# Attention in 64x64 matmuls by fours, denominators from exponentials added in pairs, and an earlier folding of W

**Profile.** The page is one execution under the profiler, slowest core; times in us unless marked ns, Lnnn a source line. Parts: engine busy times, 40 slices in busy tenths (PEclk is TensorE's granted clock), DMA queues, the critical chain, the costliest instruction groups (busy, mean ns, idle before and its releaser), DMA issues.

```text
span 763.3 us, 15603 instructions; the slowest of 8 cores (759.6 to 763.3 us)
## 1 busy us (share of the span) xinstructions
PE 701.6 (92%) x5321; PEld 328.2 (43%) x5321; DVE 451.6 (59%) x560; ACT 540.1 (71%) x576; POOL 295.6 (39%) x390
## 2 busy tenths in 40 slices
PE   1899999999888899888999999999999999999885
PEld 0455444444444444443444444444444444444332
DVE  3255359798554456653576555664665477546584
ACT  2345200000677688889999999999999999999644
POOL 4253046297471005432233423343334344333243
PEclk9999999999999999999999999999999999999998
DMA  8668395767640000026020211022102021022302
GB/s 198 146 153 189 58 149 130 151 136 172 108 166 1 1 2 1 1 62 106 15 70 29 55 36 50 29 43 70 43 28 63 37 43 43 29 70 43 111 1 111
DMA packets 61296, 56.32 MB, mean 74 GB/s; under 512 B 48018, under 2 KB 50450, under 8 KB 60194
## 3 DMA queue, kind: packets, MB, share of 16 engines
q1 hardware_dynamic: 54240, 40.41, 20.8%
q0 software_dynamic: 5680, 8.98, 8.2%
q10 hardware_dynamic: 1300, 5.93, 2.7%
HBM read 44.30 MB, written 8.39 MB: 69 GB/s over the span
## 4 chain that ended last, share of the span: by engine, by line
PE 81%; DVE 5%; ACT 4%; issue 4%; DMA 4%; POOL 2%; DVEq 0%; ACTq 0%; POOLq 0%; SPq 0%
PE psB L761 27%; PE psA L743 15%; PE psB L683 12%; PE psB L817 12%; PE psA L683 10%; PE psB L639 4%; DMA W<-wvt 3%; ACT xs L1184 2%; PE psA L700 1%; DMA hr<-wim 1%; ACT hr L1184 1%; POOL Msb L434 1%; DVE rec L1025 1%; DVE bst L926 1%; DVE bst L923 1%
## 5 line engine op out<-in xcount | busy, mean ns | idle before, releaser
L1184 ACT ACTIVATE xs<-psA 128x1024 bf16<-128x1024 f32 x410 | 395.6, 1035 | 136.3 <-PE psA L743 126.9
L761 PE MATMUL psB<-xs,U 64*128 64x512 bf16 x1640 | 274.3, 378 | 1.5 <-PE psB L761 0.2
L743 PE MATMUL psA<-U 64*128 64x512 bf16 x1024 | 205.2, 379 | 15.0 <-ACT xs L1184 7.0
L761 PEld LDWEIGHTS psB<-xs,U 64*128 64x128 bf16 x1640 | 93.7, 94 | 77.4 <-issue 40.1
L743 PEld LDWEIGHTS psA<-U 64*128 64x128 bf16 x1024 | 63.4, 93 | 129.1 <-issue 111.2
L1025 DVE RECIPROCAL rec<-rec 128x256 f32<-128x256 f32 x62 | 107.1, 1733 | 9.2 <-POOL rec L445 9.1
L1184 ACT ACTIVATE hr<-psA 128x1024 bf16<-128x1024 f32 x102 | 105.5, 1034 | 8.7 <-PE psA L743 7.9
L1019 DVE COPY hr<-psB 128x512 f32<-128x512 f32 x31 | 21.4, 692 | 143.1 <-PE psB L761 143.1
L444 POOL COPY rec<-hr 64x512 f32<-64x512 f32 x31 | 18.8, 606 | 206.2 <-DVE hr L1020 205.9
L683 PE MATMUL psB<-W,U 128*128 128x512 bf16 x432 | 98.1, 384 | 0.0
L761 PE MATMUL psB<-hr,U 64*128 64x512 bf16 x408 | 81.8, 376 | 0.3 <-PE psB L761 0.2
(11 more groups left out here) (164 smaller groups left out, 747.0 us busy)
## 6 DMA issues: line engine op xcount, KB each, us to landing
xs<-x SPq DMA_DIRECT2D x32, 512.0 KB, 5.2
out<-x1g SPq DMA_DIRECT2D x15, 512.0 KB, 2.7
xs<-wrm ACTq DMA_DIRECT2D x3, 1024.0 KB, 6.9
W<-wvt POOLq DMA_DIRECT2D x2, 1024.0 KB, 24.6
W<-wkpt POOLq DMA_DIRECT2D x1, 2048.0 KB, 26.7
W<-wqpt POOLq DMA_DIRECT2D x1, 2048.0 KB, 21.2
xs<-wim ACTq DMA_DIRECT2D x2, 1024.0 KB, 8.5
hr<-wim SPq DMA_DIRECT2D x2, 1024.0 KB, 6.0
```

Source lines behind the costliest of these rows:

```text
L743: ins = e.matmul(pss_of(i)[:, 8 * r:8 * r + 512], U1[r:r + 64, T * p + 128 * kt:T * p + 128 * kt + 128], U0[r:r + 64, T * p + QG * qg:T * ...
L761: ins = e.matmul((pvA, pvB)[head], U2[r:r + 64, o:o + 128], PT_of(NT * hp + kt)[r:r + 64, 512 * head:512 * head + 512], start=(k == 0), st ...
L1184: e.activation(PT_of(i), pss_of(i), AF.Exp, scale=0.125).then_inc(a_exp, 1)
```

**Starting point.**

| | before |
|---|---|
| median of 3 runs | 766.5 us |
| the profiled execution's own time, and its span | 764.8 us, 763.3 us |
| TensorE (PE) busy | 701.6 us, 92% |
| ScalarE (ACT) busy | 540.1 us, 71% |
| VectorE (DVE) busy | 451.6 us, 59% |
| GpSimd (POOL) busy | 295.6 us, 39% |
| first and last start of an attention exponential | 198.1 us, 714.7 us |
| DMA | 56.32 MB, mean 74 GB/s |
| granted TensorE clock, mean | 0.992 of full speed |

**Computes.**

```python
def attention(x, Wq, Wk, Wv, Wo):                # x is already normalized
    q, k, v = [(x @ W.T).reshape(b, t, 16, 64) for W in (Wq, Wk, Wv)]
    q, k = apply_rope(q), apply_rope(k)
    att = softmax(einsum('bhqd,bhkd->bhqk', q, k) / 8)
    return einsum('bhqk,bhkd->bhqd', att, v).reshape(b, t, c) @ Wo.T

def ffn(x, wr, wi, bias):                        # x is already normalized
    return real(ifft(fft(x, axis=-1) @ complex(wr, wi), axis=-1)) + bias

x = x + layernorm(attention(layernorm(x), Wq, Wk, Wv, Wo))
x = x + layernorm(ffn(layernorm(x), w_freq_real, w_freq_imag, bias))
```

**Change tried.**

- **64x64 matmuls.** Each scores matmul (64 rows x 128 columns of weights) becomes two of 64x64; so do those of the background tiles and of M's units. Four of them with different rows and columns of the array are issued in a row: one slot.
- **Values.** The ones beside V are gone. The two heads' values lie in one PSUM tile, head 0 on partitions 0 to 63, head 1 on 64 to 127; a key tile takes four 64x64 matmuls for both heads.
- **Denominators.** `add_two` adds the exponentials of two key tiles (128x1024 in bf16): six of eight pairs of tiles on VectorE, two on POOL. Four 64x64 matmuls with a tile of ones sum the result into a PSUM tile of their own. VectorE copies values and sums out; POOL's move across partitions is gone, and the scaling is one 128x512 product.
- **Order.** Tables give TensorE's order token by token ("bv": background on the upper rows, values on the lower; "s": sums), and VectorE's and POOL's (a: add_two, m: M's copies out, P and Q: values and sums out, r: reciprocals, x: scaling). M's units reach into the ninth pair of heads. Exponentials have eight buffers, the added ones four.
- **W.** `fold` starts in K's pass and ends in Q's, with four buffers; the first exponential waits for all of it. The table of sines and Wo are loaded in two parts.
- **The end.** ScalarE's copies of the last denominators are gone; VectorE takes the reciprocals from PSUM.

```diff
-TILE_AT = 8
+NPT = 8
+NPS = 4
...
+PE_STEADY = (
+    "bv sv sv SS", "vb vs bs SS", "bb bb sb SS", "bb v- vb SS", "vb vs bb SS", "bv bv bb SS", "s- -v -v SS",
+    "-v sv SS", "vs vs SS", "v- v- -s SS", "-v sv sv SS", "bv bb v- SS", "vb vb bs SS", "bv bv sv SS",
+    "bb bb vb SS", "vb vs bb SS")
+PE_LAST = (
...
+DVE_STEADY = "aPaQrtaaTrUaax"
...
+POOL_STEADY = "agah"
...
+ON_GPSIMD = (1, 4)
...
-    Vp = U2[:].rearrange("p (g c w j) -> p g c w j", c=NC, w=3, j=64)
-
-    PT_of = lambda i: xs[:].bitcast(BF16)[:, 4096 + 1024 * (i % NPT):5120 + 1024 * (i % NPT)] if i % NPT < 4 else hr[:, 3072:4096]
+    PT_of = lambda i: slot(PTb, i, NPT)
+    two_of = lambda j: xs[:].bitcast(BF16)[:, 4096 + 1024 * (j % NPS):5120 + 1024 * (j % NPS)]
     pss_of = lambda i: (ps0, ps1)[i % 2]
-    pvA, pvB = ps2[:, 0:512], ps2[:, 512:1024]
+    ps_val, ps_sum = ps2[:, 0:512], ps2[:, 512:1024]
+    adds_of = lambda eng, j: sum(1 for k in range(j + 1) if (k % 8 in ON_GPSIMD) == (eng == "gpsimd"))
     NSTEP = NQG * HP * NT
     OT = [W0[:, 0:4096], W0[:, 4096:8192]]
...
-            e.memset(Vp[:, g, :, 1, :], 1.0).then_inc(g_const, 1)
...
-        def sums_across(hp):
-
-            e.wait_ge(v_pv, hp + 1)
-            if hp >= 1:
-                e.wait_ge(v_ot, hp)
-            e.tensor_copy(rec[0:64, :], pvs[0][64:128, :]).then_inc(g_sh, 1)
-            e.tensor_copy(rec[64:128, :], pvs[1][0:64, :]).then_inc(g_sh, 1)
-            e.wait_ge(g_sh, 2 * hp + 2)
+        def add_two(j):
+
+            e.wait_ge(a_exp, 2 * j + 2)
+            e.tensor_tensor(two_of(j), PT_of(2 * j), PT_of(2 * j + 1), ALU.add).then_inc(g_add, 1)
...
-            if r in (3, 7):
-                edge_fold((3, 7).index(r))
-            if r >= NT and r % 2 == 1 and r < NT + 8:
-                fold((r - NT) // 2)
+            if r in (3, 5):
+                edge_fold((3, 5).index(r))
+            if r % 2 == 1 and 7 <= r < 23:
+                fold((r - 7) // 2)
...
+        def m_part(u, side, at):
+
+            (kx, ky) = M_PAIRS[u]
+            if side == "up":
+                nx = 4 + m_has_last(kx)
+                bank, k, j = (0, kx, at) if at < nx else (1, ky, at - nx)
+                turn, start = at == nx, at == 0
+                r, turned = 0, t_xturn if at == nx - 1 else None
+            else:
+                bank, k, j = (1, ky, at) if at < 4 else (0, kx, at - 4)
+                turn, start = at == 4, at == 0
+                r, turned = 64, t_yturn if at == 3 else None
+            if turn:
+                e.wait_ge(t_yturn if side == "up" else t_xturn, u + 1 - (u > 8) - (u > 14))
+            stop = at == m_size(u)[side] - 1
+            i, b, m, (stat, mov, last_stat, last_mov, col) = m_operands(k)
+            lhs, rhs = (stat(i, b, m)(j), mov(i, j)) if j < 4 else (last_stat(i, b, m), last_mov(i)[:, 0:512])
+
+            def part(c, done=None):
+                ins = e.matmul(psG[bank][c:c + 64, :], lhs[r:r + 64, c:c + 64], rhs[r:r + 64], start=start, stop=stop)
+                if c and turned is not None:
+                    ins.then_inc(turned, 1)
+                if c and done is not None:
+                    ins.then_inc(done, 1)
+            return part
...
-            for r in (0, 64):
-                ins = e.matmul(pss_of(i)[:, 8 * r:8 * r + 512],
-                               U1[r:r + 64, T * p + 128 * kt:T * p + 128 * kt + 128],
-                               U0[r:r + 64, T * p + QG * qg:T * p + QG * qg + QG], start=True, stop=True)
+            for c in (0, 64):
+                for r in (0, 64):
+                    o = T * p + 128 * kt + c
+                    ins = e.matmul(pss_of(i)[c:c + 64, 8 * r:8 * r + 512], U1[r:r + 64, o:o + 64],
+                                   U0[r:r + 64, T * p + QG * qg:T * p + QG * qg + QG], start=True, stop=True)
             ins.then_inc(t_sc, 1)
 
-        def values(hp, k):
-
-            part, kt = V_ORDER[k]
-            if k == 0 and hp == 0:
+        done_v, done_s = {"up": 0, "dn": 0}, {"up": 0, "dn": 0}
+        last_v, last_s, seen = [None], [None], [0]
+
+        def value_part(side):
+
+            k, r = done_v[side], 0 if side == "up" else 64
+            hp, kt = k // NT, k % NT
+            issued = done_v["up"] + done_v["dn"]
+            if seen[0] < k + 1:
+                e.wait_ge(a_exp, k + 1)
+                seen[0] = k + 1
+            if issued == 0:
                 e.wait_ge(a_vev, NT)
                 e.wait_ge(v_rs, NT + 15)
-            elif k == 0:
+            elif issued == 2 * NT * hp:
                 e.wait_ge(v_pv, hp)
-            elif V_ORDER[k - 1][0] != part:
-                e.wait_ge(t_v, 2 * NT * hp + k)
-            for head in (0, 1):
-                r = 64 * head if part == "up" else 64 - 64 * head
-                o = 1536 * kt + 192 * (hp % HP) + 64 * head
-                ins = e.matmul((pvA, pvB)[head], U2[r:r + 64, o:o + 128],
-                               PT_of(NT * hp + kt)[r:r + 64, 512 * head:512 * head + 512],
-                               start=(k == 0), stop=(k == 2 * NT - 1))
-            ins.then_inc(t_v, 1)
+            if last_v[0] not in (None, side):
+                e.wait_ge(t_v, issued)
+            start, stop = issued <= 2 * NT * hp, issued == 2 * NT * (hp + 1) - 1
+            done_v[side] += 1
+            last_v[0] = side
+
+            def part(c, done=None):
+                o = 1024 * kt + 128 * (hp % HP) + c
+                ins = e.matmul(ps_val[c:c + 64, :], U2[r:r + 64, o:o + 64],
+                               PT_of(k)[r:r + 64, 8 * c:8 * c + 512], start=start, stop=stop)
+                if c:
+                    ins.then_inc(t_v, 1)
+            return part
+
+        def sum_part(side):
+
+            j, r = done_s[side], 0 if side == "up" else 64
+            hp = j // 8
+            issued = done_s["up"] + done_s["dn"]
+            if j % 8 in ON_GPSIMD:
+                e.wait_ge(g_add, adds_of("gpsimd", j))
+            else:
+                e.wait_ge(v_add, adds_of("vector", j))
+            if issued == 0:
+                e.wait_ge(g_const, 2)
+            elif issued == NT * hp:
+                e.wait_ge(v_q, hp)
+            if last_s[0] not in (None, side):
+                e.wait_ge(t_sum, issued)
+            start, stop = issued <= NT * hp, issued == NT * (hp + 1) - 1
+            done_s[side] += 1
+            last_s[0] = side
+
+            def part(c, done=None):
+                ins = e.matmul(ps_sum[c:c + 64, :], sones[r:r + 64, :], two_of(j)[r:r + 64, 8 * c:8 * c + 512],
+                               start=start, stop=stop)
+                if c:
+                    ins.then_inc(t_sum, 1)
+            return part
 
...
+            ng, r = (0 if first else 1, 0) if side == "up" else (1 if first else 0, 64)
+            turned = (t_xturn if side == "up" else t_yturn) if at == (NC if what == "f" else NC - 1) else None
+            kc = at if first else at - NC - 1
+            if what == "o":
+                kc = KC_ORDER[kc]
+                lhs = OT[qg % 2][r:r + 64, QG * kc + 128 * tc:QG * kc + 128 * tc + 128]
+                rhs = W1[r:r + 64, 1024 * kc + 512 * ng:1024 * kc + 512 * ng + 512]
+            elif kc < NC:
+                lhs = h2T_of(n)[r:r + 64, 128 * kc:128 * kc + 128]
+                rhs = Msb[r:r + 64, 1024 * kc + 512 * ng:1024 * kc + 512 * ng + 512]
+            else:
+                lhs, rhs = onesb[r:r + 64, 128 * ng:128 * ng + 128], biasb[r:r + 64, :]
+
+            def part(c, done=None):
+                ins = e.matmul(ps3[c:c + 64, 512 * ng:512 * ng + 512], lhs[:, c:c + 64], rhs,
+                               start=(at == 0), stop=(at == 2 * NC))
+                if c and turned is not None:
+                    ins.then_inc(turned, 1)
+                if c and done is not None:
+                    ins.then_inc(done, 1)
+            return part
+
...
         scores(0); scores(1)
-        unit, piece, seen = 0, 0, 0
         for i in range(NSTEP):
             hp, kt = i // NT, i % NT
-            seg = SEG_M[hp][kt] if hp < HP else SEG_LAST[kt] if hp == HP * NQG - 1 else SEG[kt]
-            if kt == 0:
-                k = 0
-            if hp >= HP and kt == TILE_AT:
-                piece = 0
-            for token in seg:
-                if token == "S":
+            for token in pe_steps(hp)[kt]:
+                if token == "SS":
                     if i + 2 < NSTEP:
-                        if seen < i + 1:
+                        if seen[0] < i + 1:
                             e.wait_ge(a_exp, i + 1)
-                            seen = i + 1
+                            seen[0] = i + 1
                         scores(i + 2)
-                elif token == "V":
-                    if seen < NT * hp + V_ORDER[k][1] + 1:
-                        seen = NT * hp + V_ORDER[k][1] + 1
-                        e.wait_ge(a_exp, seen)
-                    values(hp, k)
-                    k += 1
-                elif hp < HP:
```

(160 more changed lines are left out.)

234 lines of the change are left out of this document (93 added, 141 removed), and 30 rows, old and new, of tables (PE_FIRST, PE_LAST).

**Forecast.** ScalarE and TensorE were taken to bound attention together, the exponentials alone after the change. 512 x 0.925 = 474 us plus some 7, against 517, saves 36: 766.5 - 36 = 730.5, rounded to 731 us, between 717 and 752.

**Outcome.** Change in run time: +2.0%.

The changed kernel took 787.9 us (median of 4 runs, 778.6 to 795.9) against 766.3 us: slower, by a ratio of 1.020 with a 95% interval of 1.013 to 1.027, so that it is slower clear of noise, and open whether by more than 2%. The ratio counts two of the four executions, of 784.9 and 778.6 us (mean 781.7), and leaves out two, the profiled one among them, in which the cores of one die ran over 1% longer than the other's at a lower clock.

The account below looks back on a forecast made before the run.

Parts of the forecast that it names:

- the gain: Attention: 512 steps at 0.925 us, 474 us, plus some 7 us around the product, against 517: 36 us less.
- the loss: Ahead of the first exponential: a wait for the folds may eat the about 1 us saved at the end.
- the rival to this: K's and Q's passes, follow-up theory, no chance given: POOL's folding, brought into K's pass, holds up rope.
- That 64x64 matmuls run by fours: TensorE in attention: four 64x64 matmuls run as two 64x128 did, taking half a slot from each step, 0.77 us left.
- the rival that they would not overlap: TensorE in attention: each slot costs two, 1.53 us per step, about 1,035 us in all; slower overall had chance 0.13.
- The number of slots: TensorE per attention step: 3.56 slots at 0.215 us, 0.77 us, against 4.06 and 0.87 us before.
- ScalarE's 0.904: Attention: us per exponential when left alone, five in 4.52 us; the exponentials set the pace once TensorE leaves the path.
- The pace of attention: Attention's 512 steps: 0.925 us each, 474 us, plus some 7 us around W's folding product.
- That VectorE's additions fit beside the exponentials: VectorE in attention: 14.6 us against 14.5 for 16 exponentials; fits, or holds the step a little above 0.904 us.
- The end: After the last exponential: loses ScalarE's copies of the last denominators, about 1 us.

**Why the prediction was wrong.**

It forecast 731 us, 36 us less; the kernel became slower, 788 us at the median. The change has two effects of opposite sign: the prediction priced the gain, too high, and put the loss at about 1 us.

- **The main cause of the slower time: W's loads, moved into K's pass.** This is the first step that failed. The prediction said only that a wait for the folds ahead of the first exponential might eat about 1 us, without a row for it, and had no term for what the loads do to other DMAs. The kernel before issued five of W's eight 1 MB loads between 125 and 175 us, the later ones spaced by rope's progress, and three after 205 us; the change issues all eight from 89 to 167 us, among the transposing DMAs of K and Q. On core 4 the transposes issued between 130 and 190 us took 19.5 us to landing at the median, 33.9 at most, instead of 3.3 and 7.5. Rope's four buffers stay full, VectorE waits for the transposes (53.6 us against 6.2 on core 4), the projections wait for VectorE, and the first exponential moves from 197 to 198 us to 202 to 236 us, differently on each core; the slowest sets the time. Two runs show it from both sides. Four such loads added to the kernel before at 89 and 110 us, which moves no fold and nothing of attention, gave 786.9 us against 765.9. The changed kernel with the same eight loads spread out, 5 to 17 us apart, gave 760.9 and 761.6 us, and in the profiled executions all cores within 4 us of each other.
- **What about the loads does it** is only in part known. The delay is not one of the bytes alone, as the same eight loads spread out don't cause it. Nor do two loads issued together suffice: the kernel before issued a pair at 125 us, and TensorE stayed busy 9.95 of 10 us. What the delaying pairs had beside them was Wq's 2 MB load, issued 2 us ahead of the first one (86.9 us), or W's next loads, issued before the last had landed. How many loads in flight it takes was not varied. The Trainium skill (DMA: Bandwidth & Descriptors, Issuing engines are not separate DMA queues) says that DMAs started from SyncE, ScalarE or GpSimd end up on the same 16 DMA engines and interleave. The runs agree: four loads issued from ScalarE delayed transposes issued from SyncE, up to 41.2 us to landing.
- **POOL's earlier folding** was the rival to this, and is a small part: the changed kernel with half of the loads left out and all of the folds kept took 767.7 us, and TensorE was busy 10.00 of 10 us where folds ran and no load did. VectorE's wait for POOL in the passes rose from 2.1 us to between 6 and 15 us.
- **That 64x64 matmuls run by fours, so that TensorE has less to do per step,** was right, and the rival that they would not overlap (1,035 us) fell: slots start every 0.21 us, whether of four 64x64 or two 64x128. The number of slots was too low: 3.56 counted full ones, but the new order has 46 beside 16 of scores in 16 steps (some half filled), 3.88 per step, 0.83 us at 0.215 each, an estimate. That is still under ScalarE's 0.904, and with VectorE's additions left out ScalarE was the pace indeed: it waited 0.6 us in 230 in the steady stretch.
- **The pace of attention was the mis-sized term.** The prediction took 481 us for 512 steps (0.925 us each and 7 us); measured were 504 to 508, against 513 to 517 before: 6 to 12 us gained, not 36. All of it lies beside M's product (139 exponentials in the first 150 us against 128); behind it both kernels do 370 in 350 us, 0.946 us each.
- **That VectorE's additions fit beside the exponentials is the step that failed in it.** The prediction compared sums of busy time, 14.6 us per 16 steps against 14.5, and concluded that it fits or holds the step a little above 0.904. An addition took 726 ns in the steady stretch, less than the 983 forecast, and VectorE was busy 84% (293.67 of 350 us). It fits by its sum, and yet with VectorE's additions left out and POOL's kept attention took 486 to 488 us and the steady step 0.922 us, close to the 0.925 forecast. So the additions cost back 18 to 20 us of the nearly 30 that the rest of the change gains in attention. Part of the way there can be read in the first 150 us: VectorE works in one order, and TensorE, which does too, stood 3.1 us for additions and 2.7 us for copies out of PSUM that came behind them, 0.3 us without the additions. In the steady stretch the profile shows only some 3 us of such waits; that the rest of the loss there comes the same way is likely, but not shown, nor what makes 0.922 out of 0.904.
- **A delay that nobody priced:** the new order opens attention with M's first unit, which waits for the last rope; ScalarE stood 7.4 us after two exponentials on core 2. With the loads spread and the folds early enough, the first exponential came at 197 to 198 us again, yet the kernel took 760.9 us: attention grew to 509 to 512 us, against 500 to 504 with the loads spread a little wider, where the first exponential came at 205 to 208 us, behind the ropes. Putting scores first wasn't tried.
- **The end** changed by under 1 us (48.6 to 47.8 us from the last exponential on), as forecast.

The slowest core of the profiled execution adds up: start 38 us later than before (236.3 against 198.1), attention 12 us shorter (504.6 against 516.6), the end 0.8 us shorter, together 25.4 us; 788.7 against 763.3.

**What to carry to other kernels.**

Work moved off the critical path takes its transfers along: before moving it, look at what the DMA engines do in the stretch that receives it and which short DMAs there free a buffer; spacing 1 MB loads by a semaphore was worth about 20 us here (781.7 us, by the two executions that the ratio counts, to 761.6). Work taken from TensorE and given to VectorE was paid for with 18 us of attention while VectorE was busy only 84%; a sum of busy times doesn't price it, so look at which engine waits for each new item and for what stands behind it. And read an engine's pace from counts: ScalarE was busy 98% and "waited" 4 us in 230, while its step was 0.943 us (230 / 244) against 0.904 for the same instruction back to back.

**What the runs showed of the hardware.**

- Transposing DMAs out of SBUF beside 1 MB loads from HBM, core 4: those issued between 130 and 190 us took 3.0 to 7.5 us to landing before (median 3.3) and 6.7 to 33.9 us after the change (19.5); from 190 us on, with no load of W under way, 3.0 to 4.0 us. The longest was 41.2 us, with four extra loads in the old kernel. The median over both passes is 3.2 us in all three kernels and shows none of it. The cores differ by up to 34 us in how long they are held up, in the same program.
- The delay costs TensorE its clock besides: in 10 us stretches in which it was busy 3.42 and 0.64 us the granted clock was 0.54 and 0.50, the 1.2 GHz level or close to it.
- Exponentials of 128x1024 overlap: each lasts 1.02 us or more, and five steps took 4.52 us, 0.904 each, in the kernel before. An exponential that comes up to 0.1 us late leaves no idle time in the profile. The Trainium skill (ScalarE: Activation LUTs, What ACT_TABLE_LOAD costs) gives an overlap of about 93 ns for back-to-back ACTIVATEs; here it is 1.024 - 0.904 = 0.12 us, and the measurement decides.
- A bf16 addition of 128x1024 took 0.73 us on VectorE at the mean and 2.12 us on POOL in the steady stretch. Over the run VectorE's took 0.62 us at the shortest, 0.68 at the median and 2.43 at the longest; what POOL's share in that is wasn't separated.
